# The first batch's projection as a program of its own, and the two roots of a batch's rows as one operation

### What does this kernel compute?

```python
x = x + 0.5 * _L0_ffn_ref(_layernorm(x), ...)     # layer f0
x = x + _L0_attn_ref(_layernorm(x), ...)          # layer at
x = x + 0.5 * _L0_ffn_ref(_layernorm(x), ...)     # layer f1

def _L0_ffn_ref(x, ...):                          # x is already layer-normalised
    h = _rms(x, n1_w)                             # x * rsqrt(mean(x*x) + 1.19e-7) * w
    q = _rms(heads(wq), qn_w)                     # heads(w) = (h @ w.T) by heads
    k = _rms(heads(wk), kn_w)
    v = heads(wv)
    scores = einsum(q, k) * HD ** -0.5            # causal mask, softmax
    ao = (softmax(scores) @ v) @ wo.T
    x = x + ao                                    # then top-2 of 4 experts, x + moe
```

### Which lines change?

The first batch (k = 0) leaves the shared functions. On TensorE `project_first` runs its transposes and matmuls over seven banks at once. ScalarE copies the transposed input, squares q and k from PSUM into two buffers, and makes the high and middle pieces; VectorE reduces, takes the root, scales from PSUM, and makes the rest; GpSimd keeps the low pieces. The block of constants on VectorE, with the load of a scalar at its end, now stands between the normalising and the first reduction. The last k rows of batch 0 are written, and its first k rows read back, on ScalarE's DMA queue, the others on SyncE's. The two roots of the rows of an FFN batch, taken one after the other before (`ve`, then `t3`), are taken from the variance in one log, one exponential and one Newton step over 16 columns (`ve[:, 0:2]` to `rstd_hr`), for every batch of f0 and f1. GpSimd's first memsets write 32-bit words over bf16 buffers.

```diff
@@ vector: rows
-                v.tensor_scalar(c["ve"], c["nv"], 1.0 / C, LN_EPS, ALU.mult, ALU.add).then_inc(s["v_ready"], 1)
+                nv = flat("nv", k)
+                if LAYERS[k // B][1]:
+                    step(v.tensor_scalar(ve[:, 1, :], nv, (1.0 + FFN_EPS) / C, LN_EPS * FFN_EPS, ALU.mult, ALU.add))
+                    settle()
+                v.tensor_scalar(ve[:, 0, :], nv, 1.0 / C, LN_EPS, ALU.mult, ALU.add).then_inc(s["v_ready"], 1)
...
+                to = rstd_hr[:, 2 - ways:2, ts]
+                better_root(("rows", k), value, ways * TB, to)
+                if ways == 2:
+                    v.scalar_tensor_tensor(flat("nmr", k), flat("mean", k), -1.0, rstd_hr[:, 0, ts], ALU.mult,
+                                           ALU.mult).then_inc(s["rows_ready"], 1)
...
-            def rows_3(k):
-                better_root(("rows", k, "t3"), flat("t3", k), TB, flat("rr", k))
-                step(v.tensor_tensor(flat("hr", k), flat("rstd", k), flat("rr", k), ALU.mult))
@@ sync
             for k in range(CYCLES):
                 for a in range(2):
                     for w in range(2):
-                        write(k, a, w)
+                        if (k, a, w) != (0, 1, 1):
+                            write(sp, k, a, w)
...
-                    for w in range(2):
-                        read(r, w)
+                    for w in range(2 if r else 1):
+                        read(sp, r, w)
@@ tensor
-            pe.wait_ge(consts, N_EARLY)
-            for kind, a in ALONE:
-                fill((kind, 0, a))
+            def project_first():
+                pe.wait_ge(loaded, 16 * 4)
+                for a in range(2):
+                    pe.wait_ge(first["hn"], a + 1)
+                    for j in range(G):
+                        ins = nc.tensor.transpose(PS[:, a, j * P:(j + 1) * P], first_hn[a][:, j, :], ident[:, :])
+                    ins.then_inc(first["x"], 1)
+                pe.wait_ge(consts, N_EARLY)
+                for a in range(2):
+                    pe.wait_ge(first["hnT"], a + 1)
+                    for t in range(G):
+                        ins = nc.tensor.matmul(PS[:, 2 + 2 * a + t // 2, t % 2 * 2 * C:(t % 2 + 1) * 2 * C],
+                                               first_hnT[a][:, t * P:(t + 1) * P], wffn("qkv")[:, 0:2 * C], start=True, stop=True)
+                    ins.then_inc(first["q"], 1)
+                for a in range(2):
+                    pe.wait_ge(first["scaled"], a + 1)
+                    for w in range(2):
+                        for j in range(G):
+                            ins = nc.tensor.transpose(PS[:, (6, 7, 0, 1)[2 * a + w], j * P:(j + 1) * P],
+                                                      nq[:, G * a + j, w * C:(w + 1) * C], ident[:, :])
+                        ins.then_inc(first["turned"], 1)
+                for a in range(2):
+                    for j in range(G):
+                        ins = nc.tensor.matmul(PS[:, 2 + a, j * C:(j + 1) * C], first_hnT[a][:, j * P:(j + 1) * P],
+                                               wffn("qkv")[:, 2 * C:3 * C], start=True, stop=True)
+                    ins.then_inc(first["v"], 1)
@@ scalar
-            root(*rows_root(0, "ve"))
-            root(*rows_root(0, "t3"))
+            root(*rows_root(0))
+            def copy_turned(a):
+                act.wait_ge(first["x"], a + 1)
+                nc.scalar.activation(first_hnT[a], PS[:, a, :], ACT.Copy).then_inc(first["hnT"], 1)
+            def squares(a):
+                act.wait_ge(first["q"], a + 1)
+                nc.scalar.activation(first_sq[a].rearrange("p (b c) -> p b c", b=2), PS[:, 2 + 2 * a:4 + 2 * a, :],
+                                     ACT.Square).then_inc(first["squares"], 1)
+            def high(a, w):
+                act.wait_ge(first["turned"], 2 * a + w + 1)
...
+                nc.scalar.activation(QS[0][:, w, HI, a * GW:(a + 1) * GW], bank, ACT.Copy,
+                                     scale=gain_k[:, :] if w else 1.0).then_inc(first["high"], 1)
+            def middle(a, w):
+                act.wait_ge(first["rest"], 2 * a + w + 1)
+                nc.scalar.activation(QS[0][:, w, MID, a * GW:(a + 1) * GW], rest[:, w, :], ACT.Copy).then_inc(first["middle"], 1)
+            copy_turned(0)
+            copy_turned(1)
+            squares(0)
             root(*half_root(0, 0))
+            squares(1)
+            high(0, 0)
             root(*half_root(0, 1))
-            root(*rows_root(1, "ve"))
-            root(*rows_root(1, "t3"))
+            high(0, 1)
+            middle(0, 0)
+            middle(0, 1)
+            high(1, 0)
+            high(1, 1)
+            middle(1, 0)
+            middle(1, 1)
+            write(act, 0, 1, 1)
+            act.wait_ge(written, 16 * WRITES)
+            read(act, 0, 1)
+            root(*rows_root(1))
@@ vector: start (the block of constants, unchanged, stands between the two parts)
             rows_2(0)
-            rows_3(0)
-            normalise(0, 0)
-            drain(("X", 0, 0))
...
-            for kind, a in ALONE[-4:]:
-                drain((kind, 0, a))
-                split((kind, 0, a))
+            dve.wait_ge(s["rows_ready"], 1)
+            for a in range(2):
+                for j in range(G):
+                    t = G * a + j
+                    ins = v.tensor_scalar(first_hn[a][:, j, :], x_all[:, t, :], cl["mean"][:, t, :], rstd_hr[:, 1, t:t + 1],
+                                          ALU.subtract, ALU.mult)
+                ins.then_inc(first["hn"], 1)
+            const(v.tensor_copy(ident_bf[:, :], ident[:, :]))
...
+            def scale_first(a):
+                v.tensor_tensor(nq[:, G * a:G * (a + 1), :].rearrange("p j (h d) -> p (j h) d", d=D),
+                                PS[:, 2 + 2 * a:4 + 2 * a, :].rearrange("p b (h d) -> p (b h) d", d=D),
+                                ri8[:, :].unsqueeze(2).broadcast_to([P, P, D]), ALU.mult).then_inc(first["scaled"], 1)
...
+            reduce_half(0, 0)
+            root_half(0, 0)
+            dve.wait_ge(s["root_used"], len(roots_of_dve))
+            scale_first(0)
+            reduce_half(0, 1)
+            rest_first(0, 0)
+            root_half(0, 1)
+            scale_first(1)
+            rest_first(0, 1)
+            rest_first(1, 0)
+            rest_first(1, 1)
+            dve.wait_ge(cleared, 5)
+            for a in range(2):
+                dve.wait_ge(first["v"], a + 1)
+                v.tensor_copy(V[:, 0, G * a:G * (a + 1), :, 0:D],
+                              PS[:, 2 + a, :].rearrange("p (j h d) -> p j h d", j=G, h=H)).then_inc(first["v_used"], 1)
             maxima(0)
@@ gpsimd: start
-            nc.gpsimd.memset(EK[:, :, :, :], 1.0).then_inc(cleared, 1)
-            nc.gpsimd.memset(EQ[:, :, :, :], 0.0).then_inc(cleared, 1)
+            two_ones = float(np.array([0x3F803F80], np.uint32).view(np.float32)[0])
+            nc.gpsimd.memset(EQ[:, :, :, :].rearrange("p a b c -> p (a b c)").bitcast(F32), 0.0).then_inc(cleared, 1)
+            nc.gpsimd.memset(EK[:, :, :, :].rearrange("p a b c -> p (a b c)").bitcast(F32), two_ones).then_inc(cleared, 1)
...
-            project(0)
...
+            for a in range(2):
+                for w in range(2):
+                    low(0, a, w)
+            copy_rows(0)
             attend(0, B)
```

More of the change, by code:

```diff
@@ L80 @@
             "hid_act", "hid_dve", "oe_ready", "oe_used")
+FIRST_SEMS = ("hn", "x", "hnT", "q", "squares", "scaled", "turned", "high", "rest", "middle", "v", "v_used")
 SEMS = ("hn_ready", "t_ready", "t_free", "rows_ready", "squares_ready", "reduced", "v_ready", "log_done", "root_ready",
@@ L199, in fills_of @@
     return fills
-ALONE = [(kind, a) for a in range(2) for kind in ("X", "Q0", "Q1", "V")] + [(kind, a) for a in range(2) for kind in ("QT", "KT")]
 BESIDE = {(4, 0): "X0", (4, 1): "Q00", (4, 2): "Q10", (4, 3): "V0", (5, 0): "X1", (5, 1): "Q01", (5, 2): "Q11", (5, 3): "V1",
@@ L208, in fill_order @@
 def fill_order():
-    order = [((kind, 0, a), n % 7) for n, (kind, a) in enumerate(ALONE)]
+    order = []
     for cycle in range(CYCLES):
@@ L248, in build @@
         st_all = sb("st_all", [P, NT, 6])
-        cl = {n: sb(n, [P, NT, 1]) for n in ("msum", "mdif", "m2", "mean", "md2", "nv", "ve", "rstd", "t1", "t2", "t3", "rr",
-                                               "hr", "nmr")}
+        cl = {n: sb(n, [P, NT, 1]) for n in ("msum", "mdif", "m2", "mean", "md2", "nv", "nmr")}
+        ve = sb("ve", [P, 2, TB])
+        rstd_hr = sb("rstd_hr", [P, 2, NT])
         log = sb("log", [P, P])
@@ L283, in build @@
         sq = turn_a[:, 0:2 * GW]
+        first_sq = [turn_a[:, 2 * k * GW:2 * (k + 1) * GW] for k in range(2)]
         rope_a, rope_b = (turn_a[:, 2 * k * GW:2 * (k + 1) * GW].rearrange("p (j c) -> p j c", j=G) for k in range(2))
@@ L295, in build @@
         xsT = [cut(pool_qs, k) for k in (2, 3)]
+        first_hn, first_hnT = [hn, xs], [yT[:, 0, :], hnT[:, :]]
```

(154 more changed lines are left out.)

14 lines of the change are left out of this document (4 added, 10 removed).

### Where does the old version spend its time?

One profiled execution on the slowest core, in us unless ns is written; L12 is line 12 of the kernel. 1 busy time (PEld: TensorE's weight loads), 2 busy tenths in 40 slices (PEclk: granted clock), 3 DMA queues, 4 the chain that ended last, 5 costly groups with the idle time before them and its releaser, 6 DMA issues.

```text
span 1564.3 us, 27368 instructions
## 1 busy us (share of the span) xinstructions
PE 1445.1 (92%) x10368; PEld 544.1 (35%) x10368; DVE 795.3 (51%) x2104; ACT 1266.8 (81%) x1590; POOL 317.8 (20%) x455
## 2 busy tenths in 40 slices
PE   3599999989999979999999999999899999899999
PEld 2122222225666632212222222222222322365656
DVE  6676766345566732332342352246776753455553
ACT  0599999976555549999999999999999999655564
POOL 5442433100002310320320231113243320000000
PEclk8799999999999999999999999999999999999999
DMA  4533324200000130231131131121424231000000
GB/s 142 148 92 94 108 71 128 74 2 1 1 1 1 41 90 25 60 95 25 45 107 28 45 88 47 45 87 49 138 60 135 69 111 48 1 8 14 8 14 14
DMA packets 67583, 92.11 MB, mean 59 GB/s; under 512 B 6128, under 2 KB 43248, under 8 KB 67312
## 3 DMA queue, kind: packets, MB, share of 16 engines
q1 hardware_dynamic: 67440, 90.25, 19.9%
HBM read 48.55 MB, written 41.68 MB: 58 GB/s over the span
## 4 chain that ended last, share of the span: by engine, by line
PE 48%; ACT 24%; issue 17%; DVE 6%; DMA 2%; POOL 2%; SPq 0%; ACTq 0%; POOLq 0%; DVEq 0%
ACT probs L755 23%; PE PS L614 15%; PE PS L544 12%; PE PS L559 7%; PE PS L626 6%; PE PS L462 3%; PE PS L467 1%; PE PS L598 1%; DVE oT L1047 1%; PE PS L585 1%; PE PS L457 1%; DMA EK<-k_rows 1%; PE PS L476 1%; DMA q_rows<-QS 1%; PE PS L480 1%
## 5 line engine op out<-in xcount | busy, mean ns | idle before, releaser
L755 ACT ACTIVATE probs<-PS 128x1024 f32<-128x1024 f32 (+2 forms) x1152 | 1020.6, 1065 | 42.7 <-PE PS L559 38.3
L544 PE MATMUL PS<-probs,V 128*9 128x512 f32 (+3 forms) x5120 | 588.5, 532 | 21.1 <-DVE oT L1047 16.8
L559 PE MATMUL PS<-EQ,EK 64*128 64x512 bf16 (+3 forms) x2560 | 391.9, 354 | 55.0 <-DMA EK<-k_rows 22.4
L559 PEld LDWEIGHTS PS<-EQ,EK 64*128 64x128 bf16 x2560 | 100.4, 93 | 552.5 <-ACT probs L755 486.7
L787 ACT ACTIVATE probs<-PS 128x512 f32<-128x512 f32 x208 | 122.1, 597 | 143.5 <-PE PS L614 142.9
L1047 DVE STREAM_TRANSPOSE oT<-PS 128x512 f32<-128x512 f32 x96 | 68.7, 716 | 249.8 <-PE PS L544 249.3
L614 PE MATMUL PS<-probs,w_ffn 128*128 128x512 f32 x320 | 145.7, 594 | 0.0
L544 PEld LDWEIGHTS PS<-probs,V 128*9 128x9 f32 x5120 | 77.4, 88 | 191.4 <-issue 143.5
L614 PE MATMUL PS<-QS,w_ffn 128*128 128x512 f32 x288 | 139.8, 614 | 0.0
L1441 POOL TENSOR_TENSOR turn_a<-nq 128x256 f32<-128x256 f32 x96 | 60.4, 659 | 368.3 <-DVE nq L976 367.6
L626 PE MATMUL PS<-w_ffn,probs 128*128 128x96 f32 x1024 | 119.9, 275 | 0.0
(11 more groups left out here) (126 smaller groups left out, 1006.8 us busy)
## 6 DMA issues: line engine op xcount, KB each, us to landing
EQ<-q_rows SPq DMA_DIRECT2D x96, 224.0 KB
EK<-k_rows SPq DMA_DIRECT2D x96, 224.0 KB
q_rows<-QS SPq DMA_DIRECT2D x24, 384.0 KB, 2.9
k_rows<-QS SPq DMA_DIRECT2D x24, 384.0 KB, 2.9
q_rows<-QS SPq DMA_DIRECT2D x24, 256.0 KB, 2.3
k_rows<-QS SPq DMA_DIRECT2D x24, 256.0 KB, 2.3
q_rows<-QS SPq DMA_DIRECT2D x24, 128.0 KB, 1.7
k_rows<-QS SPq DMA_DIRECT2D x24, 128.0 KB, 1.7
```

Of the source, the lines that this page charges most:

```text
L544: ins = nc.tensor.matmul(O_sums[BLOCK * h:BLOCK * h + D + 1, off:GW], V[:, k % 2, i, HH * (r % HGS) + h, :], probs[:, slot, col:col + GW - ...
L559: ins = nc.tensor.matmul(PS[:, unit.bank + j, col:col + w], EK[rows_of, r % 2, pair, i * P:(i + 1) * P], EQ[rows_of, r % 2, pair, c * GW + ...
L755: nc.scalar.activation(probs[:, unit.slot:unit.slot + unit.banks, 0:unit.width], PS[:, unit.bank:unit.bank + unit.banks, 0:unit.width], AC ...
```

### What were the times without the change?

| What | Value |
|---|---|
| Time, median of 3 | 1574.46 us (1571.01 to 1575.3) |
| Profiled execution, own time | 1565.99 us |
| Its span | 1564.3 us |
| Mean granted TensorE clock | 0.983 |
| PE busy | 1445.1 us, 92% |
| ACT busy | 1266.8 us, 81% |
| DVE busy | 795.3 us, 51% |
| POOL busy | 317.8 us, 20% |
| ACT exponential of scores, L755, x1152 | mean 1065 ns (1117 ns for 128x1024) |
| POOL squares, L1441, 128x256, x96 | mean 659 ns |
| POOL scaling, L1450, 128x256, x96 | mean 698 ns |
| DVE copy of a PSUM bank, L976 | mean 688 ns |
| Chain that ended last | PE 48%, ACT 24%, issue 17%, DVE 6%, DMA 2%, POOL 2% |

### What did the forecast say?

The opening, one batch's projection alone, delays the first scores to 56.71 us; from 57 us ScalarE's exponentials and TensorE set the pace. 1574.5 - 10.5 (opening) - 2 (later FFN batches) = 1562 us, in 1554 to 1569.

### What happened to the run time?

The edit saved 0.66% of the run time.

The kernel took 1560.8 us (median of 8 runs, 1560.24 to 1565.62) against 1571.98 us before (median of 8, 1569.49 to 1575.3). The ratio is 0.9934, 95% interval 0.9919 to 0.9949: 10.4 us of 1572 less, between 8.0 and 12.7.

The account below looks back on a forecast made before the run.

Parts of the forecast that it names:

- 10.5 us saved in the opening: Opening, one batch's projection running alone: first scores matmul near 46 us instead of 56.71, so 10.5 us less.
- 2 us later: Six FFN batches beside the attention: one log and one exponential less each, 0.29 us apiece; 2 us where ScalarE limits.
- the second stretch: Opening, from the first reduction (near 22 us) to the last low piece (near 36.5 us).
- Squares out of PSUM on ScalarE: First batch's projection: GpSimd's squares, 2.3 us per half, become one ScalarE operation of 1024 columns, near 1.1 us.
- scaling out of PSUM on VectorE: First batch's projection: GpSimd's scaling, 2.4 us per half, becomes one VectorE operation of 1024 columns, near 1.3 us.
- the writing of the rows: Opening, behind the last piece (near 36.5 us): last k rows land some 3 us later, first scores near 46 us.
- the block of constants: VectorE, ahead of the first reduction: waits for weights near 15 or 17 us, so the reduction starts near 22, not 17.5.
- the strongest way to no gain: Opening: VectorE stalls behind late weights, ScalarE holds high and middle pieces, rows come no sooner; 1573 us, no chance given.
- the second DMA queue: Opening, reading the rows back: the first read splits over two queues and takes 1 to 2 us less.
- the predicted 46 us: End of the opening: first scores matmul near 46 us, where it started at 56.71 us before.
- The count of what the first batch loses: Opening, second root of the rows (10.3 to 12.3 us): a log and five small VectorE steps removed, about 1.9 us.

### Why was the prediction right, and where its terms were off?

The prediction was 1562 us, in 1554 to 1569, from 10.5 us saved in the opening and 2 us later; measured were 1560.8 us, and 10.4 us less than before in paired runs (8.0 to 12.7). That 1562 is so near is partly luck: the sum took 12.5 us, more than the change gave, from a start of 1574.5 us, where eight runs of the kernel before have their median at 1571.98. Inside the opening, too, a last piece that came 2.4 us sooner than foreseen made up for most of the 3.9 us that its rows took longer.

**The main cause.** The gain is the opening, in which one batch's projection runs alone ahead of all attention. Its first scores matmul came at 47.55 us after 56.71, 9.16 us sooner, and nothing that follows can start before it. With the fused roots alone, and the old projection, the kernel took 1569.24 us, ratio 0.9986 (0.9973 to 1.0); with the two roots again from the second batch on, and the new opening kept, 1562.17 us, ratio 0.9933, as with the whole change (0.9934). So the new opening carries it, with its own share of the fused roots in it.

**Where the 9.16 us lie.** 3.07 us up to the first reduction (22.46 to 19.39 us), 6.29 from there to the last low piece (21.02 to 14.73 us), and 0.20 given back from there to the first scores. The prediction had the second stretch nearly to the point: it put 14.5 us between them. Squares out of PSUM on ScalarE (1.02 us, foreseen 1.1) and scaling out of PSUM on VectorE (1.24 us, foreseen 1.3) replaced 2.3 and 2.4 us on GpSimd. With the high and middle pieces put back on VectorE the stretch took 17.43 us: 2.7 of the 6.3 us are ScalarE's help with the pieces. That the rest is the squares and the scaling is argued from these durations; no run puts them back alone.

**Not shortened: the writing of the rows.** The prediction put the first scores 9.5 us behind the last piece: some 3 us for the last k rows to land, and a read made 1 to 2 us shorter. It took 13.43 us, as before (13.23). The last k rows, 384 KB, took 5.7 us from issue to landing (3.3 in the kernel before), and from the end of the last piece to the first read it was 6.79 us in both kernels, where about 4.5 had been left for it. The profiles show why sooner pieces don't help by themselves: the DMA engines were 97% busy at 330 GB/s from 39 to 48 us before, and 94% busy at 306 GB/s from 29.5 to 40 us after. The first rows were issued 9.71 us sooner (38.28 to 28.57) and the first read 9.36 us sooner: with the engines full in between, the start of the writing counts as much as the last piece. This is read from the traces; no run moved the first piece alone. Where the pieces themselves lag it is otherwise: with the high and middle pieces back on VectorE the first rows went out at 28.35 us, but the first read only at 43.05, and the DMA engines were 71% busy between 29 and 43 us.

**Wrong in size: the block of constants.** The prediction let the reduction start near 22 us, behind weights at 17 us and about 5 us of constants as they took before. The weights landed at 16.5 us, and the block and its scalar load took 2.89 us where they had taken 5.02. Two parts were shorter. The scaling of 128x1156 took 0.82 us and not 1.80, and in the kernel before it ran beside a GpSimd operation (42.33 to 43.48 us). The load of the scalar, with the gap behind it, took 0.91 us and not 1.96; its lines in the chain of the kernel before are these, and why it was shorter is not shown:

```profile
45.36 0.98 DVEq L1408
46.38 0.22 DVEq L1408
...
46.77 0.54 issue
```

The price of the scaling was that of its company, and was wrongly taken along. The Trainium skill, in SBUF — State Buffer, section SBUF: two separate sides, says that a pair of SBUF ports is common to GpSimd and to VectorE operations in a 2-port mode or, against a GpSimd operation that reads SBUF, with two SBUF inputs, and goes to whichever starts first, for the whole instruction. The traces agree that one of the two waits: the scaling took 1.80 us with a GpSimd operation of 1.15 us beside it, 0.82 alone. Which one waits can turn: with the block behind the projection the scaling took 0.84 us, and a GpSimd operation whose record begins 0.05 us later took 1.04 us, where its like took 0.45. In the slow case the VectorE record begins first as well, by 0.03 us, so the order of the records doesn't tell which will wait. With the block moved behind the projection the reduction started at 15.84 us and the last piece ended 3.5 us sooner, but the shift rows went out 1.45 us later, and the first scores came at 46.73, only 0.8 us sooner (ratio 0.9926, 0.9913 to 0.994), where two profiles of one opening already differ by 0.67 us. So that the rows would come as late as before, the strongest way to no gain, was far off.

**Wrong: the second DMA queue.** That reads split over two queues take 1 to 2 us less was a step that failed, and the prediction gave no row for it. Reads took 6.64 us on two queues, 6.44 before on one; with everything on one queue 5.89 us, first scores at 47.85 us, ratio 0.9937 (0.9924 to 0.9951). The split does save issue time: the first k rows' read was issued 1.04 us behind that of the q rows before, and 0.01 us behind it after. The reads took longer all the same. The k rows of ScalarE's queue then share the engines with the reads of the next group, which SyncE issues meanwhile; that this is the cause is read from the order of issues and wasn't tested. The Trainium skill, in DMA: Bandwidth & Descriptors, section Issuing engines are not separate DMA queues, says that all queues end on the same 16 engines and that issuing from several saves only issue time; by that rule the split gives nothing but that, and the one-queue run agrees. Against the predicted 46 us the first scores came at 47.55: the last piece 2.4 us sooner, the writing of the rows some 2.3 us longer than allowed, and the reads some 1.6 us longer.

**Not shown: 2 us later.** The prediction took off 2 us for one log and one exponential less, 0.29 us each, in six batches beside the attention; twelve of 0.29 us are 3.5 us, and it gave no working for 2. With the two roots put back there the ratio was 0.9933 against 0.9934, each with some 0.0014 to either side, which is 2.2 us. ScalarE was busy 1.03 us longer behind the first scores and the stretch was 0.8 us longer. The term is 0 to 1 us by these readings; 2 us is more than they show, though not excluded. It didn't spoil the total, since the range and the interval of the measurement leave room for it. The count of what the first batch loses was short as well: a log, an exponential and seven VectorE steps stood between 10.3 and 12.3 us, and not a log and five steps; the sum used the time, which was right.

**Missed: the memsets.** The prediction gave GpSimd's 32-bit memsets nothing. VectorE's mean over 128x8 took 1.24 us before, 1.20 with the fused roots alone, and 0.17 us in the changed kernel; where it was long it ended with the memset of EQ, 3.51 us in bf16, 1.80 as 32-bit words. The first normalising starts 3.31 us sooner (12.37 to 9.06), of which the fused roots alone gave 1.24 us. In the changed kernel little of that reaches the end: the reduction waits for weights and constants until 19.39, and the squares had been ready since 16.57. The old memsets in the changed kernel were not tried, so what they are worth there is open.

### What carries over to other kernels?

When a stage runs alone, look at it by its own chain, not by the engines' busy shares: 6.3 us came from such a look, 2.7 of them from giving idle ScalarE a part, the rest most likely from reading PSUM directly in fewer and wider operations. Before moving an operation, ask what ran beside it when its time was taken; a duration that holds a wait for another engine moves with that company and not with the operation. When the head is shortened, find out what lands next, here weights at 16.5 us and DMA engines that are over 90% busy with the rows, since a gain ahead of such a wait isn't passed on in full.

### What did the runs show of the hardware beyond what was expected?

- Small VectorE operations that met a GpSimd one took about as long as the rest of it: 1.20 us for a 128x8 one (0.17 alone) with a memset, 1.15 us for a 128x128 one (0.29 alone) with a subtraction of 1.15 us. It can also be GpSimd that waits: 1.04 us for a 128x128 scaling of 0.45 us, beside a VectorE operation that kept its own 0.84 us.
- The time behind the first scores went with how long the clock stood at half there. It was 1507.6 us in the profiled execution before (20.5 us at half clock), 1513.0 in that of the changed kernel (37 us), 1511.2 to 1513.8 in three of the variants (34 to 38 us), 1511.5 with the fused roots alone (31 us), and 1509.4 with the pieces on VectorE (27 us). So a pair of profiles can hide or feign 5 us of 1500; here it hid more than half of the gain.
- The first read of rows, 896 KB for the first group, took 5.9 to 7.8 us over seven profiles of nearly the same DMAs, with no order that the number of queues explains: 5.89, 6.44 and 7.76 us on one queue, 6.64, 6.78, 7.12 and 7.51 us on two.
